# A graph layer on one core: gathers paced one by one, three places apart, instead of in groups of four

### Which function is being tuned?

```python
N, D, M, TOPK = 12500, 128, 200000, 16        # src, dst: int32 (M,), sorted by dst
h = jnp.maximum(_layernorm(x, axis=-1), 0.0)
Qv, Ku = h @ W_Q.T, h @ W_K.T
score = jnp.einsum('md,md->m', Qv[dst], Ku[src]) * (1.0 / np.sqrt(D))
score = score * jnp.exp(-edge_weight)
# within each dst: the 16 best scores are kept, softmax over them gives alpha
msgs = h[src_s] @ W_msg.T
agg = jax.ops.segment_sum(alpha[:, None] * msgs, dst_s, num_segments=N)
out = x + jax.nn.relu(h @ W_self.T + agg)
```

### What does the change do?

The groups and four of the seven semaphores for them go. Each gather of tile t from 3 on waits until the one of tile t - 3 has landed (tiles 1 and 2 wait for tiles 13 and 14 of the block before, tile 3 keeps its wait for the last tiles of the block before). Tile t counts on semaphore t modulo 3. `landed(b, t)` is the count at which tile t of block b has landed, and VectorE waits for each of three tiles ahead of a group of scores.

```diff
--- before.py
+++ after.py
@@ -49,7 +49,6 @@
     RED = [8, 10]
     GP = [5, 5, 4, 4]
     SURE = 16
-    PARTS_G = [(0, 4), (4, 8), (8, 12), (12, 16)]
     CH = [16, 16, 16, 14, 14, 12, 10]
     NCH = len(CH)
     C0 = [sum(CH[:c]) for c in range(NCH + 1)]
@@ -222,8 +221,7 @@
         s_st = [sem(f"s_st{q}") for q in range(2)]
         s_g = [sem(f"s_g{q}") for q in range(2)]
         s_er = sem("s_er")
-        s_gp = [sem(f"s_gp{k}") for k in range(4)]
-        s_gl = [sem(f"s_gl{k}") for k in range(3)]
+        s_gp = [sem(f"s_gp{k}") for k in range(3)]
         s_relay = sem("s_relay")
         s_fl = sem("s_fl")
         s_fg = sem("s_fg")
@@ -257,8 +255,8 @@
         q0 = [sum(GQ[:g]) for g in range(5)]
         p0 = [sum(GP[:g]) for g in range(4)]
 
-        def first_three(b, k):
-            return 16 * (3 * (b + 1) - (b if k == 0 else 0))
+        def landed(b, t):
+            return 16 * (5 * b + t // 3 + 1 - (b if t % 3 == 0 else 0))
 
         class Once:
 
@@ -612,23 +610,25 @@
                 if b == 2:
                     VS.wait(eng, "zero2")
                 AC.wait(eng, b - 4, "cp")
-                for k, (t0, t1) in enumerate(PARTS_G):
-                    for t in range(max(t0, 1 if b else 0), t1 - 1):
-                        gather(b, t, s_gp[k])
-                    if k == 0 and b > 0:
+                for t in range(1 if b else 0, SURE - 1):
+                    if t == 3 and b > 0:
                         eng.wait_ge(s_g[0], total)
                         eng.sem_inc(s_er, 1)
-                    gather(b, t1 - 1, s_gl[k] if k < 3 else s_g[0])
-                    if k < 3:
-                        eng.wait_ge(s_gp[k], first_three(b, k))
+                    elif t >= 3:
+                        eng.wait_ge(s_gp[t % 3], landed(b, t - 3))
+                    elif b > 0:
+                        eng.wait_ge(s_gp[t], landed(b - 1, t + 12))
+                    gather(b, t, s_gp[t % 3])
+                eng.wait_ge(s_gp[0], landed(b, 12))
+                gather(b, SURE - 1, s_g[0])
                 eng.reg_add(total, total, 16)
+                eng.wait_ge(s_gp[1], landed(b, 13))
                 for t in range(SURE, T):
                     with eng.If(n > (t - 1) * 128):
                         gather(b, t, s_g[0])
                         eng.reg_add(total, total, 16)
                 if b + 1 < B:
                     n = edges_of(b + 1)
-                eng.wait_ge(s_gp[3], first_three(b, 3))
             eng.wait_ge(s_g[0], total)
             eng.sem_inc(s_er, 1)
             walk, general = relay(eng, "Pool")
@@ -763,8 +763,8 @@
             def scores(b):
                 for g in range(5):
                     if g < 3:
-                        eng.wait_ge(s_gp[g], first_three(b, g))
-                        eng.wait_ge(s_gl[g], 16 * (b + 1))
+                        for t in range(4 * g + 1, 4 * g + 4):
+                            eng.wait_ge(s_gp[t % 3], landed(b, t))
                     else:
                         eng.wait_ge(s_er, b + 1)
                     if g < 4:
```

### What does the profiler show before the change?

The page is one execution under the profiler, slowest core; times in us unless marked ns, Lnnn a source line. Parts: engine busy times, 40 slices in busy tenths (PEclk is TensorE's granted clock), DMA queues, the critical chain, the costliest instruction groups (busy, mean ns, idle before and its releaser), DMA issues.

```text
span 3183.9 us, 46326 instructions
## 1 busy us (share of the span) xinstructions
PE 1672.5 (53%) x15212; PEld 1475.6 (46%) x15213; DVE 1451.9 (46%) x4913; ACT 992.5 (31%) x3179; POOL 1515.1 (48%) x1614
## 2 busy tenths in 40 slices
PE   0246455455554554655555545545555555555556
PEld 0135445454454554544555445445454444445545
DVE  5145444444444443544444534544444444444445
ACT  4123223233232332323332323323333232333333
POOL 4454454544544445445455444444544445445541
PEclk9866676666676766667676766666676667666767
DMA  6322222222221222222222222222221222222210
GB/s 195 115 61 61 63 62 61 60 63 58 62 66 56 65 63 59 63 59 66 60 61 65 65 57 60 58 64 64 61 64 56 62 58 63 64 59 65 66 56 21
DMA packets 118627, 207.44 MB, mean 65 GB/s; under 512 B 32423, under 2 KB 77635, under 8 KB 117613
## 3 DMA queue, kind: packets, MB, share of 16 engines
q0 software_dynamic: 50192, 103.42, 12.5%
q1 hardware_dynamic: 68190, 101.02, 9.8%
HBM read 187.87 MB, written 16.44 MB: 64 GB/s over the span
## 4 chain that ended last, share of the span: by engine, by line
another core or an unknown queue 35%; PE 24%; issue 16%; ACT 11%; DVE 9%; DMA 2%; ACTq 1%; SPq 1%; DVEq 0%; POOL 0%; POOLq 0%
PE pU L1094 17%; ACT OT L955 5%; ACT X L980 3%; PE pT L1058 2%; PE pS L1101 2%; DVE Dm L806 1%; PE pT L1069 1%; DVE X L777 1%; ACTq L962 1%; DVE s L782 1%; DMA wts<-in_L_gnn_W_msg 1%; ACT ex L972 1%; DMA META_table<-stt 1%; PE pG L1058 1%
## 5 line engine op out<-in xcount | busy, mean ns | idle before, releaser
L596 POOL DMA_INDIRECT X<-H_table,idx x782 | 741.3, 948 | 787.6 <-PE pU L1094 495.3
L596 POOL DMA_INDIRECT E<-H_table,idx x782 | 740.5, 947 | 779.6 <-PE pU L1094 444.9
L955 ACT ACTIVATE OT<-pT 128x512 bf16<-128x512 f32 (+1 forms) x500 | 275.0, 550 | 1462.6 <-remote 1258.1
L980 ACT ACTIVATE X<-OT,w 128x125 f32<-128x125 bf16 x1792 | 529.8, 386 | 31.7 <-DVE w L860 20.0
L1069 PE MATMUL pT<-identb,O 125*128 125x128 bf16 x1800 | 203.8, 236 | 607.0 <-issue 425.6
L1069 PEld LDWEIGHTS pT<-identb,O 125*128 125x128 bf16 x1800 | 124.7, 102 | 655.4 <-issue 484.2
L851 DVE TENSOR_REDUCE we<-pAW 128x54 f32<-128x162 f32 x100 | 32.6, 326 | 825.2 <-remote 824.5
L1094 PE MATMUL pU<-X,E 128*128 128x125 f32 x1800 | 321.5, 349 | 63.7 <-issue 45.1
L1094 PEld LDWEIGHTS pU<-X,E 128*128 128x128 f32 x1800 | 304.1, 262 | 81.2 <-issue 80.9
L1101 PE MATMUL pS<-Dm,OT 128*128 128x145 bf16 x1800 | 270.0, 321 | 133.1 <-issue 130.5
L1094 PE MATMUL pU<-X 128*128 128x125 f32 x1800 | 317.4, 353 | 38.2 <-issue 19.0
(11 more groups left out here) (169 smaller groups left out, 2181.6 us busy)
## 6 DMA issues: line engine op xcount, KB each, us to landing
rawi<-D_table SPq DMA_DIRECT2D x50, 576.0 KB
ewt<-D_table SPq DMA_DIRECT2D x50, 576.0 KB
E<-H_table,idx POOLq DMA_INDIRECT x782
X<-H_table,idx POOLq DMA_INDIRECT x782
MR<-META_table SPq DMA_DIRECT2D x400, 9.0 KB
hb<-H_table SPq DMA_DIRECT2D x100, 62.5 KB
xb<-in_x SPq DMA_DIRECT2D x100, 62.5 KB
out<-ob SPq DMA_DIRECT2D x100, 62.5 KB
```

The costliest lines, as they stand in the source:

```text
L596: return eng.indirect_dma_start(out=Et[q][:, t * 128:(t + 1) * 128], out_offset=None, in_=H, in_offset=bass.IndirectOffsetOnAxis(ap=idx[b ...
L955: AT.mark(eng.activation(OT[b % 3][:, q0[g]:q0[g] + GQ[g], :].rearrange("p t n -> p (t n)"), pT[:, 0:GQ[g] * 128], ACT.Copy), b, f"T{g}")
L980: last = eng.activation(weighted(c)[:, t * 128:t * 128 + NB], OT[c % 3][:, t, 0:NB], ACT.Copy, scale=w[:, t:t + 1])
```

### How long did it take before?

| | |
|---|---|
| median of 3 runs | 3152.91 us (3141.1 to 3165.11) |
| the profiled execution | 3185.64 us, span 3183.9 us |
| busy: PE / PEld | 1672.5 (53%) / 1475.6 (46%) us |
| busy: DVE / ACT / POOL | 1451.9 (46%) / 992.5 (31%) / 1515.1 (48%) us |
| chain that ended last | another core or an unknown queue 35%; PE 24%; issue 16%; ACT 11%; DVE 9%; DMA 2% |
| DMA queue of the gathers (q0 software_dynamic) | 50192 packets, 103.42 MB, 12.5% of 16 engines |
| granted TensorE clock, mean | 0.689 |

### Did it help?

Run time went up by 3.7%.

The kernel with the change took 3279.59 us (median of 10 runs, 3262.0 to 3292.42) against 3164.13 us before on the same chips (10 runs, 3141.1 to 3195.76): 1.0371 times as long, 95% interval 1.0334 to 1.0408. Slower by 3.7%, where 3120 us had been forecast.

The account below looks back on a forecast made before the run. Burst length was taken to lie on the path, though GpSimd is half idle. Savings less added waits, net 0.3 to 0.7 us a block, gave 30 to 70 us; not every block gains: 3152.9 - 33 = 3120 us, range 3050 to 3190.

Parts of the forecast that it names:

- the end of a burst of gathers releases VectorE and ScalarE, and so lies on the path: Between gathers and aggregation: both engines stand about 11 us, resuming 0.7 and 2.1 us after a burst's last gather; unpriced alone.
- the waits between groups are time lost, about 105 us to be won: GpSimd's waits between gather groups: of 193.4 us in 295 waits, the change saves about 105 us, 1.05 us a block.
- a gather waiting three places back would practically never wait: GpSimd's gathers: three places at 1.25 us are 3.75 us against 2.75 us seen, so the usual wait vanishes.
- a wait already met costs 0.03 to 0.06 us: GpSimd ahead of gathers: about eleven added waits a block, mostly already met, cost 0.3 to 0.7 us a block.
- three outstanding gathers in place of up to five cost nothing: GpSimd's gather stream: fewer gathers outstanding, three instead of up to five, should cost nothing.
- The way to the other side: In bursts: without pauses, held-back engines wait to burst end more often, or met waits cost over 0.1 us; about 3195 us.

### Why was the prediction wrong?

The main cause: while GpSimd issues a burst of gathers (the some 16 of one block) without a pause, TensorE's semaphores, and so its results, reach ScalarE and VectorE late, and the change removed the short pauses that let part of them through. The weights that TensorE gathers came a median of 13.0 us after their matmul's end in the profile, 10.6 us before the change. With only the pauses removed from the kernel before, groups and semaphores kept, it became 1.0229 times as long (1.0177 to 1.0281); with the pauses put back into the changed kernel at their old length it came to 3183.43 us, 0.9823 times the kernel before, and at twice that length to 2680.55 us, 0.8286 times. The change itself took 3279.59 us, 1.0371 times. So removing the pauses cost 2.3% in the one structure and between 5 and 6% in the other (1.0371 over 0.9823, from two chips); why it is not the same is not shown.

- **That the end of a burst of gathers releases VectorE and ScalarE, and so lies on the path: right, and not enough.** The prediction read it from one burst, with VectorE resuming 0.7 us after its last gather. In the kernel before this was true of only 41 of the 79 blocks in which TensorE's gathered weights came over 6 us late; the rest were released inside the burst.
- **That the waits between groups are time lost, about 105 us to be won: the step that failed.** The burst did get shorter, by 123 us over all blocks. But the waits were not simply lost: they were the openings for TensorE's results. Without them, work that had been done during the burst moved behind it, and the time between bursts grew from 1039 to 1249 us, 210 us. The traces account for 87 us of the 97 us in span.
- **That a gather waiting three places back would practically never wait: right.** 18.6 us of waits for landings were left of 193.4 us, and the starts stood 1.25 us apart.
- **That a wait already met costs 0.03 to 0.06 us: wrong.** Nearly every gather of the changed kernel has such a wait, and the usual gap ahead of it stayed at 0.30 us. A met wait cost nothing in GpSimd's stream.
- **That three outstanding gathers in place of up to five cost nothing: not contradicted.** With almost no wait for a landing left, the limit hardly acts.
- **The way to the other side** (pauses let the held-back engines through) was the real mechanism, but priced at 0.4 us a block, 3195 us in all; the kernel took 3279.59 us, 1.15 us a block over the 3164.13 us before. The price came from no row. What hangs on a pause is much more than its own length: with pauses of 1.05 us TensorE's weights, ended at 1507.95, were taken at 1509.33; in an even stream those ended at 1608.24 were taken at 1621.31, 12 us later.

That the pauses do it, and neither the semaphores nor the count of waits, is shown from both sides: one more wait, long met, in the kernel before made the landing wait an instruction of its own, lengthened its pauses from about 0.5 to 1.0 us and took the time to 0.8475 of before. An instruction more is not what does it: with the pauses put back short there is one too, and that kernel took 3183.43 us. Nor is it the length of the burst: with three pauses a block in which every gather issued had to land, the longest bursts of all, the kernel took 2903.58 us. There the other bound shows, since GpSimd and the landings it waits for make up most of the chain (DMA 38%, POOL 31%). Of what was run, three pauses of about 1.05 us a block were best.

With the 17% came a faster TensorE clock: the granted clock was 0.751 on the mean with the long pauses back, 0.689 before and 0.686 after the change. TensorE was not busy for less time by it (1695.1 us against 1672.5 us before), but what part of the 17% the clock gave is not separated. In the 3.7% it can play little part, with 0.689 and 0.686.

What stays open is what carries the delay inside the chip. It concerns TensorE: of 4462 recorded semaphore rises behind ScalarE's and VectorE's instructions in the changed kernel all but 21 came within 0.03 us of an instruction's end. The Trainium skill, Perfetto Trace Analysis, section Tensor Engine Instruction, says that a matmul's end in the profile is an estimate and that the semaphore is pushed once PSUM has acknowledged the bytes. The trace agrees as far as it can: the modelled ends stayed on time while the semaphores of the gathered weights came up to 17 us later. Whether the matmul itself, its writes or its semaphore was late cannot be told from these runs. More traffic than the gathers make did not do it in the one stretch looked at: from 1619 to 1621 us of the kernel before, SyncE's transfers moved 152 and 382 KB in two microseconds, and aggregation's semaphores rose 0.014 us after their matmuls; the gathers move about 66 KB in 1.25 us. Gathers of fewer bytes at the same pace were not tried.

How long a pause has to be is not sharp either. In the changed kernel a block's last gather started at 1619.56, after 2.65 us without a gather, and results of TensorE that had ended at 1606.91 and 1608.24 were released at 1619.74 and 1621.28 only.

### What carries over to other kernels?

When several engines resume just after one engine's burst ends, and the profile names no releaser, ask whether that burst holds back their semaphores before making it denser; then a wait that looks like lost time may be the opening through which the others run. Compare the time at which a producer's instruction ends with that at which its semaphore rises. Test it by lengthening the pauses as well as by taking them away: here one wait more, in the right place, was worth 15%, and spreading the waits so that no pause was left cost 3.7%.

### What did the runs show of the hardware?

- TensorE's semaphores rose 0.014 us behind the modelled end while GpSimd was idle, and a median of 13.0 us behind it for the gathered weights under an even stream of indirect gathers. Semaphores of ScalarE and VectorE rose with the end of their instructions throughout (all but 21 of 4462 recorded rises within 0.03 us).
- Landings were not late. From the start of a gather to the last recorded rise of its own semaphore 2.27 us passed in the even stretches of the changed kernel (median of 843), 2.35 us for the last gather of a burst, with nothing behind it (median of 97). That 3779 of 4504 recorded rises in the even stretches (84%) came 0.9 to 1.1 us after the start of some gather says no more than this: some 2.2 us to the first landings, less the 1.25 us between two starts.
- The form of a wait counts. A wait that is part of the gather let it start a median of 0.48 us after the last recorded rise of the landing that it waited for (295 waits of the kernel before). Where the wait stands as an instruction of its own, 0.93 us passed (300 waits), 0.736 us of it from the start of that instruction. Which of two waits becomes the separate one depended on their order in the program, and swapping them changed the time from 2680.55 to 3183.43 us.
